# GpSimd splits each half of an expert's weights in four pieces of 512 columns instead of one of 2048

**Trace summary.** The page is one execution under the profiler, slowest core; times in us unless marked ns, Lnnn a source line. Parts: engine busy times, 40 slices in busy tenths (PEclk is TensorE's granted clock), DMA queues, the critical chain, the costliest instruction groups (busy, mean ns, idle before and its releaser), DMA issues.

```text
span 382.6 us, 6809 instructions
## 1 busy us (share of the span) xinstructions
PE 310.1 (81%) x2019; PEld 279.0 (73%) x2020; DVE 236.0 (62%) x494; ACT 118.0 (31%) x239; POOL 238.6 (62%) x164
## 2 busy tenths in 40 slices
PE   0896829879596659960986999999999999999971
PEld 0674829768485549950985899899999989899971
DVE  2588887996958987711979675545568433333230
ACT  1464323413132141210024243343434334343410
POOL 1687464665616940678929987858989544565431
PEclk9999667978699669995699899999999999999998
DMA  8926393311321331231543434423550353454322
GB/s 241 253 60 185 125 296 82 110 59 58 106 81 48 110 111 41 72 111 61 179 140 127 158 126 138 149 112 124 163 201 21 56 74 50 56 82 47 37 28 27
DMA packets 22995, 41.17 MB, mean 108 GB/s; under 512 B 2622, under 2 KB 19456, under 8 KB 20672
## 3 DMA queue, kind: packets, MB, share of 16 engines
q0 software_dynamic: 7056, 24.46, 23.5%
q1 hardware_dynamic: 15264, 15.93, 15.5%
q10 hardware_dynamic: 656, 0.55, 0.5%
HBM read 29.01 MB, written 11.90 MB: 107 GB/s over the span
## 4 chain that ended last, share of the span: by engine, by line
PE 24%; DVE 23%; DMA 22%; POOL 13%; issue 10%; another core or an unknown queue 3%; POOLq 3%; ACT 1%; SPq 0%; DVEq 0%; ACTq 0%
DMA out_tokens<-y_all,dest 12%; POOL ring L361 7%; DMA h_after_attention<-h 5%; PE ps L808 5%; PE ps L858 5%; PE ps L810 5%; PE ps L809 5%; DVE hid L1157 4%; POOL ring L360 3%; PE ps L674 3%; DVE hid L1156 2%; POOLq L504 2%; DMA xp<-in_patches 2%; DMA h2f<-h_after_attention 2%
## 5 line engine op out<-in xcount | busy, mean ns | idle before, releaser
L361 POOL TENSOR_TENSOR ring<-stage,ring 128x2048 fp32r<-128x2048 f32 (+1 forms) x21 | 84.6, 4028 | 1.8
L507 POOL DMA_INDIRECT out_tokens<-y_all,dest x25 | 39.1, 1564 | 41.6 <-DMA out_tokens<-y_all,dest 28.4
L1325 DVE TENSOR_TENSOR hgT<-ps,hgT 128x512 fp32r<-128x512 f32 x50 | 32.2, 685 | 45.0 <-ACT hgT L664 39.5
L808 PE MATMUL ps<-ring,hgT 128*128 x200 | 57.9, 290 | 2.2 <-DVE y_all L1334 1.5
L810 PE MATMUL ps<-ring,hgT 128*128 x200 | 56.0, 280 | 0.0
L809 PE MATMUL ps<-ring,hgT 128*128 x200 | 55.8, 279 | 0.0
L360 POOL TENSOR_SCALAR ring<-stage 128x2048 fp32r<-128x2048 f32 (+1 forms) x21 | 36.5, 1740 | 15.6 <-PE ps L810 7.1
L656 ACT ACTIVATE hg<-ps 128x512 f32<-128x512 f32 x50 | 30.0, 600 | 48.9 <-PE ps L810 48.1
L858 PE MATMUL ps<-ring,hid 128*128 128x256 f32 x216 | 32.9, 303 | 13.6 <-DVE base L1165 11.5
L808 PE MATMUL ps<-ring,xgT 128*128 x100 | 41.7, 417 | 1.1 <-issue 0.7
L858 PEld LDWEIGHTS ps<-ring,hid 128*128 128x128 f32 x216 | 31.5, 210 | 14.6 <-issue 11.7
(11 more groups left out here) (167 smaller groups left out, 683.3 us busy)
## 6 DMA issues: line engine op xcount, KB each, us to landing
stage<-in_w_up POOLq DMA_DIRECT2D x9, 1024.0 KB, 5.3
stage<-in_w_dn POOLq DMA_DIRECT2D x9, 1024.0 KB, 5.2
slots<-gact SPq DMA_DIRECT2D x1, 3262.5 KB, 14.6
xg<-slots SPq DMA_DIRECT2D x25, 130.5 KB
xp<-in_patches SPq DMA_DIRECT2D x6, 288.0 KB, 7.2
h_after_attention<-h SPq DMA_DIRECT2D x4, 276.0 KB
h2f<-h_after_attention SPq DMA_DIRECT2D x8, 128.0 KB, 2.1
ring<-in_tok_w SPq DMA_DIRECT2D x1, 768.0 KB, 5.8
```

The source lines that it names most:

```text
L361: return nc.gpsimd.tensor_tensor(lo, stage[:, part, c0:c1], hi.bitcast(F32), ALU.subtract)
L507: pool.indirect_dma_start(out, bass.IndirectOffsetOnAxis(ap=dest[:, t:t + 1].bitcast(U32), axis=0), y_all[:, t, :], None, compute_op=ALU.a ...
L808: nc.tensor.matmul(o, a[0], b[0], start=n == 0, stop=False)
L1325: v.tensor_tensor(hgT[:, c, 1, 4 * half:4 * half + 4, :], ps[:, turned_bank + half, :].rearrange("p (k t) -> p k t", k=4), hgT[:, c, 0, 4 ...
```

**Old kernel.**

| what | value |
|---|---|
| time, median of 3 runs | 385.5 us |
| time of the profiled execution | 384.38 us |
| its span | 382.6 us |
| busy: TensorE / VectorE / ScalarE / GpSimd | 81% / 62% / 31% / 62% of the span |
| splits on GpSimd, L360 and L361 | 36.5 and 84.6 us busy, 21 of each |
| additions, L507 | 25, 39.1 us busy, 28.4 us idle for earlier additions |
| chain that ended last, by engine | PE 24%, DVE 23%, DMA 22%, POOL 13%, issue 10% |

**Task.**

```python
h = _L0_tok_ref(x, cls_token, cls_pos_embedding, ln1_g, ln1_b, W, bias, ln2_g, ln2_b)
h = jnp.concatenate([h, txt], axis=1)
h = h + _L0_attn_ref(_layernorm(h, axis=-1), wq, wk, wv)
h = h + _L0_ffn_ref(_layernorm(h, axis=-1), shared_up, shared_down, routed_up, routed_down, router_w)

def _L0_ffn_ref(x, shared_up, shared_down, routed_up, routed_down, router_w):
    H, F, E_SHARED, E_ROUTED, K = (256, 1024, 1, 8, 2)
    def _expert(x, w_up, w_down):
        h = jax.nn.gelu(jnp.einsum('bsh,hf->bsf', x, w_up), approximate=False)
        return jnp.einsum('bsf,fh->bsh', h, w_down)
    ...
    for e in range(E_ROUTED):
        y = _expert(x, routed_up[e], routed_down[e])
        routed_out = routed_out + gates[..., e:e + 1] * y
    return shared_out + routed_out + x
```

**Change tried.** In prepare_half, the one call that splits the 2048 columns of a half becomes a loop over four pieces of 512 columns. Each piece runs both operations, with its own wait of the lo part for the hi part; the semaphore that frees the staging buffer is raised after the last piece. It holds for the down half of expert 1 and both halves of experts 2 to 8, 15 halves in all; the shared expert and the up half of expert 1 were split in pieces of 1024 columns already and stay so.

```diff
@@ -374,7 +374,9 @@
                 elif x in (RING - 1, RING) and part == 0:
 
                     pool.wait_ge(ffn_done, 1)
-                split(x, part, 0, UPW).then_inc(w_free, 1)
+                for c in range(0, UPW, UPW // 4):
+                    last = split(x, part, c, c + UPW // 4)
+                last.then_inc(w_free, 1)
                 if part == 1:
                     turn_done(x)
                 load_weights(2 * x + part + 2)
```

**Forecast.** GpSimd's splits and the additions behind them were taken to bound the kernel: six halves after 252 us add 6.9 us, less 0.25 us of slack, +6.6 us, so 392.1 us, range 389.5 to 395.5.

**Effect.** New time over old: 1.009, so slower.

The kernel takes 388.0 us after the change and 385.7 us before it (medians of 20 executions each): ratio 1.009, 95% interval 1.007 to 1.011. Executions of one kernel spread by up to 2% (380.9 to 388.4 us before), and the ratios here leave the slow ones out on both sides, so a ratio can differ from the quotient of the two medians beside it. The profiled execution took 387.06 us with a span of 385.3, against 384.38 and 382.6 before.

What follows compares the result with a forecast made beforehand.

Steps and rivals of the forecast that it cites:

- GpSimd's splits and the additions behind them set the end: From 252.43 us GpSimd never waits for another engine until its splits are over; the 25 additions follow, first at 297.50.
- 0.25 us of the cost: Slack at the very end between the additions' landing (last but one 374.92 us) and VectorE's last y_all (375.17).
- a half costs 1.15 us more: Each half cut in four: +0.8 us of fixed costs in hi and lo forms, +1.15 with three more waits and switches.
- the waits of 2.37 and 4.77 us ahead of experts 5 and 6: GpSimd's waits, released by TensorE, absorb some 7 us added by four halves from 199 us and two of expert 5.
- the six halves behind: The six halves after 252 us add 6.9 us, with only 0.25 us of slack to absorb it: +6.6 us.
- TensorE's releases were taken to stay at their times: TensorE releases the waits ahead of experts 5 and 6, and does not want these weights yet.
- nothing moves ahead of 199 us: The account begins with GpSimd's splits from 199 us and gives no term for anything earlier.

**Why the prediction was wrong.**

The main cause of the outcome: the change costs 15.6 us of GpSimd time in the 12 halves behind the shared expert (experts 3 to 8), and most of that does not reach the end. Shorter waits ahead of experts 5 and 6 take up 6.4 us, the 25 additions run 0.8 us shorter, and 5.7 us are won ahead of the 12 halves, which the forecast did not have; +2.7 us of the span are left. The 5.7 come from VectorE: with four pieces it is no longer held for 4.6 us by one GpSimd instruction, the shared expert ends earlier, and those 12 halves start at 193.79 us, not at 199.49. Run alone, the two parts go opposite ways: with only the three early halves (the down half of expert 1 and both of expert 2) in four pieces the kernel took 0.983 of the time before (0.977 to 0.990), with only the 12 later ones 1.038 (1.025 to 1.051); the whole change gives 1.009 (1.007 to 1.011).

- **That GpSimd's splits and the additions behind them set the end.** Right. The last addition started at 378.41 us and waited for an earlier one to land, while the last y_all had been started at 365.28. The forecast let 0.25 us of the cost be absorbed there; it was 0.80.
- **That a half costs 1.15 us more.** Right in kind, a little small: 1.30, that is 15.58 us over 12 halves. Of the 1.15, 0.8 were longer durations and 0.35 the gaps of three more switches each way; it came to 1.14 and 0.16. The lo form at 512 columns had been put at 1.21 us, from 4.59 at 2048 and the shortest one at 1024, 2.34; it took 1.29. By 4 x 1.29 against 4.60 its fixed part is 0.19 us and not 0.09. The Trainium skill, "GPSIMD Engine Reference", section "3.1 Elementwise — side-by-side cycle accounting", gives about 156 ns for VectorE's dispatch of one instruction and says that GpSimd's passes two software hops; and it has 4497 ns for a tensor_tensor of 2048 float32 columns on GpSimd, where this trace has 4593. By this term alone the kernel would have been slower still.
- **That the waits of 2.37 and 4.77 us ahead of experts 5 and 6 absorb the cost of the six halves before them.** Nearly right: the waits fell by 6.38 us, to 0.50 and 0.26 us in which GpSimd waits for no other engine, against 7.87 us of cost. So 1.49 us got through, where nothing had been forecast, and all 12 halves are one unbroken chain; the six halves behind cost 7.71, not 6.9. That TensorE's releases were taken to stay at their times was wrong, as the tiles came earlier (VectorE's third y_all started at 222.88 us, before at 232.39), but it made no difference: six halves at 1.30 us use up 7.1 us of waits with the releases where they were.
- **That nothing moves ahead of 199 us.** This is the step that failed: the forecast put no term at all, and gave no reason, for the three halves that are cut in pieces ahead of that time, and the term is -5.70 us. GpSimd has slack there, but those halves run beside VectorE, which sets when the tiles can start. In the kernel before, VectorE's conversion and subtraction of hid (the two parts of the shared expert's activations), 0.35 and 0.56 us when nothing disturbs them, took 3.02 and 4.77 us beside the down half of expert 1, and ended as GpSimd's instructions ended. In pieces of 512 columns none of that stretch took more than 1.43 us, and GpSimd's stores of the tokens by slot, which wait for VectorE's router, began at 150.07 us instead of 154.43. With only this half in four pieces they began at 149.50, and the kernel took 381.2 us (ratio 0.990, 0.979 to 1.001). Without this term the same account gives 8.4 us more than before, inside the forecast range.
- **Length of an instruction or GpSimd's time?** When the three halves stayed in one piece and were given about 1.4 us of further GpSimd work each, the ratio was 1.001 (0.994 to 1.009), and VectorE's operations were still held for 4.77 and 4.78 us. So it is the unbroken length that holds VectorE. The Trainium skill, "SBUF — State Buffer", section "SBUF: two separate sides", says that VectorE and GpSimd share a pair of ports as an exclusive lock, held for the whole instruction, so that the other blocks in full, and that a VectorE operation with two SBUF inputs needs the pair when GpSimd's reads SBUF. This case agrees: 4.52 us of GpSimd, and 4.77 us for a subtraction of 0.56.

The trace of the kernel before already showed the hold. Beside the splits of expert 3 VectorE's scalar_tensor_tensor on 25 numbers took 4.11 us and ended with GpSimd's lo form (206.12 and 206.08):

```profile
201.47 4.61 POOL L361 TENSOR_TENSOR ring<-stage,ring 128x2048 fp32r<-128x2048 f32 x1
201.63 0.35 DVE L1313 TENSOR_REDUCE ytab<-ecmp 1x25 f32<-1x200 f32 x1
202.01 4.11 DVE L1314 SCALAR_TENSOR_TENSOR ytab<-small,rtab 1x25 f32<-1x25 f32 x1
```

and the chain of waits runs through VectorE's hid (L1157) at 133 and at 187 us, 4.8 us each, directly under two lo forms of GpSimd. A chain that passes through an operation much longer than its shape explains is a sign to look at what the other engine does at that moment. Busy time alone is no such sign: VectorE was busy 235.8 us with only the early halves in pieces, where the kernel gained (236.0 before the change), and 217.4 us with only the later ones, where it lost. Still open is why the kernel with only the 12 later halves in pieces was timed dearer than the 2.2% of this account, when its profiled execution, 392.54 us and the fastest of five, agreed with it.

**What to carry to other kernels.**

Cutting a long GpSimd instruction costs a fixed part of about 0.19 us per piece and operation here, and it buys VectorE a way in between the pieces: cut where VectorE is on the path of the end, and leave whole where GpSimd is. In this kernel VectorE is on it beside the three halves ahead of the tiles, and the kernel with only those cut ran at 0.983 of the time before. When an edit touches one of two engines that hold each other up, price its effect on the other one's durations before taking any release time of it as fixed.

**What the runs showed of the hardware that was not expected.**

- The hold goes both ways, and a VectorE operation that is there first need not get through first. The conversion of hid that took 3.02 us had begun 0.9 us ahead of GpSimd's hi form and ended 0.2 us after it. GpSimd's pieces of 512 columns, 0.62 and 1.29 us mostly, took 0.72 to 0.74 and 1.45 to 1.48 us while VectorE's hid operations alternated with them.
- Not every VectorE operation is held. In the last block above TENSOR_REDUCE, started 0.16 us into GpSimd's lo form of 4.61 us, took 0.35 us, and the SCALAR_TENSOR_TENSOR after it, with two inputs in SBUF, was held to the end. The Trainium skill, "SBUF — State Buffer", section "Who interferes with whom", says that VectorE's two-input instructions contend with a GpSimd instruction that reads SBUF, and that tensor_reduce never does on this chip; the two lines agree. VectorE's conversion of hid has one input and was held for 3.02 us all the same; the same section of the Trainium skill says of such a cast that it can run in a two-port mode and then contends, and no run here tells in which mode it ran.
- TensorE was done 9.4 us earlier with its last tile and the kernel ended 2.7 us later: with the additions queued behind the splits on GpSimd, time won on the tiles beyond the start of that chain is worth nothing. With only the 12 later halves in pieces the last tile was 6.1 us earlier, and the kernel 1.038 times as long.
